# Placing two samples of a feature side by side in ET, and moving six one-hots from VectorE to ScalarE

### What is the reference?

```python
e = jnp.stack([tbl_f[ids[:, f]] for f in range(27)], axis=1)   # 512 x 27 x 128
z = jnp.einsum('bfd,bgd->bfg', e, e)[:, TRIL_I, TRIL_J]        # 512 x 351
h = jnp.concatenate([z, dense_ctx], axis=1)                    # 512 x 367
h = jnp.maximum(h @ W_top1 + b_top1, 0.0)                      # 367 -> 512
h = jnp.maximum(h @ W_top2 + b_top2, 0.0)                      # 512 -> 256
y = h @ W_top3                                                 # 256 -> 1
```

### Which lines change?

ET's order becomes pair of samples, slot, place in the pair, so that two samples of one slot are neighbours in memory. PE's products read slots at a step of two words, and the host's order of samples within a tile changes to match. For features 1, 4, 7, 8, 10 and 11 of the looked-up ones, ACT makes two one-hots instead of one, and DVE six. The counts that hold gathers back are restated for the new numbers. The ids go ahead of the first half table in the DMA queue; tables are issued one feature earlier in relation to the rows of ids, and the weights of the layers later. On PE (and in ACT's copies) turn 11 moves behind the fourth quarter of tile 1 and the first turn of Z.

```diff
-COMPARED = [n - 1 for n in CHUNKS]
+TWO = (1, 4, 7, 8, 10, 11)
+COMPARED = [n - 2 if f in TWO else n - 1 for f, n in enumerate(CHUNKS)]
+FOUND_AT = [0, *accumulate(n - m for n, m in zip(CHUNKS, COMPARED))]
...
-ONEHOTS_BEFORE = {n: min(COMPARED_AT[N_LOOK], (7 * n - 18) // 3) for n in range(4, 40)}
-CHUNKS_BEFORE = {n: CHUNK_AT[N_LOOK] - 9 + 3 * (n - 40) for n in range(40, 43)}
+ONEHOTS_BEFORE = {n: COMPARED_AT[(n - 3) // 3] + 1 + n % 3 * 2 for n in range(4, 39)}
+CHUNKS_BEFORE = {n: CHUNK_AT[N_LOOK] - 12 + 3 * (n - 39) for n in range(39, 43)}
...
-        distance = sb("distance", [P, batch], F16)
+        distance = sb("distance", [P, 2, batch], F16)
...
-        ET = sb("ET", [P, batch, SLOTS])
+        ET = sb("ET", [P, batch // NEAR, SLOTS, NEAR])
...
-            sp.dma_start(half(tbl[:, 0, :], 0), half(looked[0], 0)).then_inc(half_in[0], DMA)
             sp.dma_start(ids_all[:, :, :], ids_rows.rearrange("(t p) f -> p t f", t=TILES)).then_inc(ids_in, DMA)
-            sp.dma_start(half(tbl[:, 0, :], 1), half(looked[0], 1)).then_inc(half_in[1], DMA)
+            for h in range(2):
+                sp.dma_start(half(tbl[:, 0, :], h), half(looked[0], h)).then_inc(half_in[h], DMA)
...
             load_table(2)
+            sp.wait_ge(tbl_in[1], DMA)
+            load_table(3)
             for f in range(3, N_LOOK):
                 load_row(f)
-                load_table(f)
+                if f + 1 < N_LOOK:
+                    load_table(f + 1)
...
-                if 6 <= f < 6 + len(k1):
-                    load_w1(f - 6)
-                if 9 <= f < 9 + 2:
-                    load_w2(f - 9)
+                if f >= N_LOOK - len(k1):
+                    load_w1(f - N_LOOK + len(k1))
+            for h in range(2):
+                load_w2(h)
...
-                        first = t * P + 64 * h + 2 * (r * STEPS + n)
-                        two = ET[:, first:first + 2, :]
+                        pair, place = divmod(r * STEPS + n, NEAR)
+                        first = (t * P + 64 * h) // NEAR + 2 * pair
+                        two = ET[:, first:first + 2, :, place]
...
-            turn(11)
             products(1, 3)
             turn_z(0)
+            turn(11)
...
-            return ET[:, t * P:(t + 1) * P, at:at + size], ps_x[n % 2][:, 0:size, :].rearrange("d f p -> d p f")
+            return (ET[:, t * P // NEAR:(t + 1) * P // NEAR, at:at + size, :],
+                    ps_x[n % 2][:, 0:size, :].rearrange("d f (q s) -> d q f s", s=NEAR))
...
-            make_onehot(0, 0, 3)
+            make_onehot(0, 0, 2)
             subtract_first(0)
+            make_onehot(0, 2, 4)
             subtract_first(1)
-            make_onehot(0, 3, COMPARED[0])
+            make_onehot(0, 4, COMPARED[0])
...
             def last_onehot(f):
-                at = CHUNK_AT[f] + COMPARED[f]
-                number = VOCAB_AT[f] + COMPARED[f]
...
+                for c in range(COMPARED[f], CHUNKS[f]):
+                    act.activation(distance[:, c - COMPARED[f], :], ids_row[:, f % ROWS, :], ACT.Abs,
+                                   bias=vocab[:, VOCAB_AT[f] + c:VOCAB_AT[f] + c + 1], scale=-1.0).then_inc(distance_ready, 1)
+                for c in range(COMPARED[f], CHUNKS[f]):
+                    at = CHUNK_AT[f] + c
+                    act.wait_ge(distance_ready, FOUND_AT[f] + c - COMPARED[f] + 1)
+                    if at >= ONEHOTS:
+                        act.wait_ge(chunk_done, at - ONEHOTS + 1)
+                    act.activation(onehot[:, at % ONEHOTS, :], distance[:, c - COMPARED[f], :], ACT.Relu, bias=1.0,
+                                   scale=-1.0).then_inc(onehot_act, 1)
...
-                act.copy(ET[:, :, f], ps_l[f % 2][:, 0:batch]).then_inc(et_l, 1)
+                act.copy(ET[:, :, f, :], ps_l[f % 2][:, 0:batch].rearrange("d (q s) -> d q s", s=NEAR)).then_inc(et_l, 1)
...
-    order = [32 * (2 * (p // 64) + p % 2) + p % 64 // 2 for p in range(P)]
+    order = [32 * (2 * (p // 64) + p % 4 // 2) + 2 * (p % 64 // 4) + p % 2 for p in range(P)]
```

More of the change, by code:

```diff
@@ L33 @@
 TILES = 4
+NEAR = 2
 TURNS = TILES * GROUPS
@@ L191, in load_row @@
                     sp.wait_ge(onehot_ready, COMPARED_AT[f - ROWS + 1])
-                    sp.wait_ge(onehot_act, f - ROWS + 1)
+                    sp.wait_ge(onehot_act, FOUND_AT[f - ROWS + 1])
                 sp.dma_start(ids_row[:, f % ROWS, :], ids_look[f, :, :]).then_inc(row_in[f % ROWS], DMA)
@@ L289, in look_up @@
                     else:
-                        pe.wait_ge(onehot_act, f + 1)
+                        pe.wait_ge(onehot_act, FOUND_AT[f] + c - COMPARED[f] + 1)
                     pe.matmul(ps_l[f % 2][:, 0:batch], high[:, f % HIGHS, c, :], onehot[:, at % ONEHOTS, :],
@@ L593, in _ @@
             dve.memset(Z[:, :, n_in:len(k1) * P], 0.0).then_inc(edge_ready, 1)
-            dve.memset(ET[:, :, FEATURES:SLOTS], 0.0).then_inc(edge_ready, 1)
+            dve.memset(ET[:, :, FEATURES:SLOTS, :], 0.0).then_inc(edge_ready, 1)
             dve.wait_ge(vocab_ready, 1)
-            make_onehot(0, 0, 3)
+            make_onehot(0, 0, 2)
             subtract_first(0)
+            make_onehot(0, 2, 4)
             subtract_first(1)
-            make_onehot(0, 3, COMPARED[0])
+            make_onehot(0, 4, COMPARED[0])
             for f in range(1, N_LOOK):
@@ L654, in last_onehot @@
             def last_onehot(f):
-                at = CHUNK_AT[f] + COMPARED[f]
-                number = VOCAB_AT[f] + COMPARED[f]
                 act.wait_ge(row_in[f % ROWS], (f // ROWS + 1) * DMA)
                 if f:
-                    act.wait_ge(onehot_act, f)
+                    act.wait_ge(onehot_act, FOUND_AT[f])
                 else:
                     act.wait_ge(vocab_ready, 1)
[L663 to L669, removed]
+                for c in range(COMPARED[f], CHUNKS[f]):
[8 more added lines that the diff above has]
+                                   scale=-1.0).then_inc(onehot_act, 1)
             def keep_looked_up(f):
                 act.wait_ge(chunk_done, CHUNK_AT[f + 1])
-                act.copy(ET[:, :, f], ps_l[f % 2][:, 0:batch]).then_inc(et_l, 1)
+                act.copy(ET[:, :, f, :], ps_l[f % 2][:, 0:batch].rearrange("d (q s) -> d q s", s=NEAR)).then_inc(et_l, 1)
             def keep_turned(n):
@@ L775, in _ @@
             keep_turned(10)
-            keep_turned(11)
             keep_products(1, 3)
             keep_zt(0)
+            keep_turned(11)
             pack(1)
```

### What did one profiled run look like?

The page is one execution under the profiler, slowest core; times in us unless marked ns, Lnnn a source line. Parts: engine busy times, 40 slices in busy tenths (PEclk is TensorE's granted clock), DMA queues, the critical chain, the costliest instruction groups (busy, mean ns, idle before and its releaser), DMA issues.

```text
span 109.3 us, 2434 instructions
## 1 busy us (share of the span) xinstructions
PE 97.3 (89%) x936; PEld 79.1 (72%) x936; DVE 74.8 (68%) x157; ACT 62.9 (58%) x110; POOL 67.8 (62%) x74
## 2 busy tenths in 40 slices
PE   4959899989999769999999999289999985999993
PEld 4846577656776558888768999169888845999991
DVE  5597999999999999999993257607654140662131
ACT  5263797988837994999971455537640131363210
POOL 3187777887777878777787777767788850000000
DMA  2879968969588798781211122212221210000000
GB/s 39 269 245 373 336 165 226 279 140 378 163 316 306 210 343 283 271 315 41 54 48 48 48 66 60 57 48 54 56 57 50 57 48 0 6 6 0 0 0 1
DMA packets 8621, 14.92 MB, mean 136 GB/s; under 512 B 3557, under 2 KB 4069, under 8 KB 8610
## 3 DMA queue, kind: packets, MB, share of 16 engines
q1 hardware_dynamic: 6546, 10.57, 28.2%
q0 software_dynamic: 1920, 3.94, 14.2%
q10 hardware_dynamic: 144, 0.26, 0.7%
HBM read 14.76 MB, written 0.00 MB: 135 GB/s over the span
## 4 chain that ended last, share of the span: by engine, by line
PE 49%; POOL 18%; DMA 15%; issue 7%; DVE 6%; POOLq 1%; ACT 1%; SPq 0%
POOL X L267 16%; PE ps_l L291 14%; PE ps_l L293 13%; DMA X<-in_tbl,ids_all 9%; PE ps_g L335 5%; PE ps_x L308 3%; DMA ids_all<-in_ids 3%; DVE low L515 3%; DMA early<-in_tbl 3%; DVE onehot L534 3%; PE ps_l L375 3%; PE ps_x L375 2%; PE ps_x L392 2%; PE ps_l L335 2%; PE ps_l L392 2%
## 5 line engine op out<-in xcount | busy, mean ns | idle before, releaser
L267 POOL DMA_INDIRECT X<-in_tbl,ids_all x60 | 65.4, 1090 | 20.8 <-issue 13.3
L291 PE MATMUL ps_l<-onehot,high 128*128 128x512 f32 x96 | 39.0, 406 | 2.9 <-DVE low L523 1.5
L534 DVE TENSOR_SCALAR onehot<-ids_row,vocab 128x512 fp32r<-128x512 int32 x84 | 38.1, 503 | 2.4 <-DMA ids_row<-in_ids_look 1.2
L293 PE MATMUL ps_l<-onehot,low 128*128 128x512 f32 x96 | 37.8, 393 | 0.0
L291 PEld LDWEIGHTS ps_l<-onehot,high 128*128 128x128 f32 x96 | 18.0, 187 | 12.6 <-DVE onehot L534 4.1
L293 PEld LDWEIGHTS ps_l<-onehot,low 128*128 128x128 f32 x96 | 18.1, 188 | 1.9
L645 ACT CAST high<-early 128x1024 fp32r<-128x1024 f32 x11 | 11.7, 1063 | 9.1 <-DMA early<-in_tbl 9.1
L674 ACT COPY ET<-ps_l 128x512 f32<-128x512 f32 x12 | 13.3, 1112 | 3.2 <-PE ps_l L293 3.2
L308 PE MATMUL ps_x<-ident,X 128*128 128x128 f32 x60 | 9.5, 278 | 5.0 <-DMA X<-in_tbl,ids_all 5.0
L515 DVE TENSOR_TENSOR low<-early,high 128x1024 fp32r<-128x1024 f32 x11 | 13.4, 1219 | 0.7 <-ACT high L645 0.7
L308 PEld LDWEIGHTS ps_x<-ident,X 128*128 128x128 f32 x60 | 6.9, 140 | 7.8 <-DMA X<-in_tbl,ids_all 6.2
(11 more groups left out here) (58 smaller groups left out, 74.2 us busy)
## 6 DMA issues: line engine op xcount, KB each, us to landing
early<-in_tbl SPq DMA_DIRECT2D x11, 512.0 KB, 4.5
ids_row<-in_ids_look SPq DMA_DIRECT2D x11, 256.0 KB, 3.6
w<-in_W_top SPq DMA_DIRECT2D x4, 256.0 KB
X<-in_tbl,ids_all POOLq DMA_INDIRECT x60, 3.0
early<-in_tbl SPq DMA_DIRECT2D x2, 256.0 KB, 3.7
ids_row<-in_ids_look ACTq DMA_DIRECT2D x1, 256.0 KB, 4.0
w<-in_W_top SPq DMA_DIRECT2D x1, 248.0 KB
ids_all<-in_ids SPq DMA_DIRECT2D x1, 54.0 KB, 3.7
```

The costliest lines, as they stand in the source:

```text
L267: pool.indirect_dma_start(out=X[:, t % 2, at, :], out_offset=None, in_=tables[f][:, :], in_offset=bass.IndirectOffsetOnAxis(ap=ids_all[:, ...
L291: pe.matmul(ps_l[f % 2][:, 0:batch], high[:, f % HIGHS, c, :], onehot[:, at % ONEHOTS, :], start=(c == 0), stop=False)
L293: pe.matmul(ps_l[f % 2][:, 0:batch], low[:, f % RING, c, :], onehot[:, at % ONEHOTS, :], start=False, stop=(c == CHUNKS[f] - 1)).then_inc( ...
L534: dve.tensor_scalar(onehot[:, at % ONEHOTS, :], ids_row[:, f % ROWS, :], vocab[:, VOCAB_AT[f] + c:VOCAB_AT[f] + c + 1], None, ALU.is_equal ...
```

### How long did it take before?

| what | us |
|---|---|
| time, median of 3 runs (lowest to highest) | 112.14 (111.27 to 112.84) |
| the profiled execution's own time | 111.1 |
| its span | 109.3 |
| busy PE / DVE / ACT / POOL | 97.3 / 74.8 / 62.9 / 67.8 |
| DVE's 11 subtractions (low), busy and mean | 13.4, 1.219 |
| PE: a matrix product of a look-up in the chain of waits | 0.23 |
| PE: a turn of four features in the chain of waits | 0.44 |
| look-ups on PE, first start to end | 6.78 to about 59.8 |

### What was predicted before the run?

VectorE, almost without gaps, was taken to set the gathers' pace, and the last gather the end. Gathers some 2.5 us earlier plus 0.3 us for ids first made about 2.8 us less: 109.3 us, range 106.9 to 111.9.

### Did it help?

The edit saved 3.4% of the run time.

The kernel took 107.74 us (median of 10 executions, 107.39 to 109.16) where the kernel before took 111.98 us (10 executions, 110.95 to 113.33). The ratio is 0.966, with a 95% interval of 0.962 to 0.970. The profiled execution took 107.58 us with a span of 105.8 us, against 109.3, so 3.5 us less.

The account below looks back on a forecast made before the run.

Parts of the forecast that it names:

- the move of turn 11: On TensorE and in ScalarE's copies: turn 11 placed later, counted as nothing in the forecast.
- The path: End of the kernel: it hangs on gathers, the last one's landing releasing the final turn about 19 us before the end.
- the lock: Look-ups: GpSimd's long gather overlaps VectorE's subtraction, its extra 0.5 us a collision locking gathers to VectorE's 4.43 us period.
- The term for the one-hots: Look-ups: six one-hots off VectorE, 0.45 us each, 2.7 us; period about 4.2 us, gathers some 2.5 us earlier.
- the opening: Start of the DMA queue: ids first gives perhaps 0.3 us more.
- the faster copies: ScalarE's twelve copies into ET: from 1.11 us to near 0.56, giving back up to 6.6 of 8.1 us added.
- its slower case: ET's copies stay at 1.1 us and stepped reads stretch products by 2 us: about 116 us; slower by over 2% 0.09.
- ScalarE's sum per feature: Look-ups: ScalarE needs near 4.1 us a feature, or about 4.6 us if ET's copies stay at 1.1 us.
- The stepped reads: TensorE's products reading ET at a step: priced at zero, as no row showed one.
- The sum: Whole kernel: about 2.8 us less, 109.3 us; faster by over 2% 0.57, within 2% 0.34.

### Why was the prediction right, and where it was not?

**The main cause.** The kernel is faster because the indirect gathers of the look-up stage end 4.0 us earlier: the last one starts at 84.16 us instead of 88.17, and the span is 105.8 us instead of 109.3. Between the gathers of the look-ups POOL waits for nothing that the profile shows; a gather that VectorE's subtraction overlaps takes up to 1.53 us instead of 0.94, and so the gathers run in step with VectorE. VectorE's last subtraction started at 51.20 us instead of 53.89, of which 0.75 us is an earlier start (the subtraction of table 1 at 8.79 us instead of 9.54) and 1.94 us are the one-hots that it no longer makes in between. The first gather clear of that last subtraction followed it by 3.63 us instead of 4.94, since the gathers had won one place against the subtractions. The three sum to 4.0 us. In each of the five profiled executions with that place the distance is 3.62 or 3.63 us, though the first gather started anywhere from 4.12 to 5.54 us: the gathers' own start is not what counts.

Two parts of the change make it up. With ScalarE's second one-hots alone undone, the last gather came 1.91 us later and the span was 107.3 us. With the queue of loads and VectorE's order of the first feature alone undone, it came 2.15 us later and the span was 108.0 us. The two sum to 4.06 us, against the 4.01 us to be explained. That leaves nothing at the gathers for the move of turn 11 (a turn on TensorE, put behind other products), which was not undone by itself.

**The path was named rightly.** The prediction said that the end hangs on the last gather's landing, and that gathers are locked to VectorE's period, whose fullness sets the pace. Both stand for this change. With the waits on one-hot counts removed the gathers kept their pace (last gather at 84.69 us, against 84.16), so the lock lies in the overlap of instructions and not in the program's waits. In step, a gather that meets the subtraction ends 0.8 us behind it, which ties three gathers to each feature. A shorter period helps only while that step is kept: with eleven subtractions replaced by multiplications, 0.53 us shorter each, VectorE was done 3.8 us sooner and the first gather clear of them started 0.9 us later.

Why such an overlap holds a gather is beyond what the rows show by themselves. The Trainium skill, page "SBUF — State Buffer", section "Who interferes with whom", says that VectorE and GpSimd share one pair of ports as an exclusive lock, taken by a VectorE instruction with two SBUF inputs against GpSimd work that reads SBUF, and by one-input instructions in a two-port mode. The trace agrees as far as it goes: the subtraction with two inputs held gathers to 1.53 us, and the one-input multiplication that took its place, 0.69 us for 1024 elements, held them up to 1.61 us. That a gather counts as work that reads SBUF, and that the multiplication ran in a two-port mode, no run here shows.

**The term for the one-hots was nearly right.** It was put at about 2.5 us of earlier gathers for 2.7 us of VectorE's time. One one-hot is worth 0.39 us of period, not 0.45, and the sixth is made behind the last subtraction, where it holds nothing back: 5 x 0.39 = 1.95 us, measured 1.91. Of this 0.4 to 0.5 us was lost in the tail, where VectorE's block transposition starts 0.47 us after its last input instead of 0.09. That loss is in every run in which ScalarE makes the second one-hots and in neither of the two in which it doesn't; why was not found. One thing goes with it: in all six executions with the loss the last 8 KB fetch of instructions on queue q14 comes 0.65 us behind the start of the last transposition (94.1 us in the kernel after), in the two others 12 us ahead of it (84.9 us in the kernel before); that it is the cause is not shown.

**The term that was mis-sized is the opening.** "ids first in the queue gives perhaps 0.3 us more" was far too low. Undoing all of the opening and the loads cost 2.15 us. With the ids alone put back to second place, VectorE's last subtraction and the last gather both came 1.1 us later, and the gathers kept their place; the medians of that run and the kernel after lie 0.7 us apart. The rest, 1.06 us, comes with the remainder of that part, and it is the lost place (1.24 us, with the last subtraction 0.19 us earlier). The traces point to the halves of the first subtraction, which the change sets apart by one-hots, though this was not tried apart from the later order of loads: with them back to back the second gather took 1.63 us, the fourth then began 0.38 us behind the start of table 1's subtraction and took 1.66; with them apart both took 0.94, the fourth having begun 0.31 us ahead of that subtraction. I had looked at the lock in the steady stage only. A gather that slips through unheld at the start keeps its lead of a place against all later subtractions.

**ET's new layout did not do what the sum used it for.** The prediction made the faster copies (1.11 us down to 0.61, as forecast) the condition for ScalarE to take the one-hots, and its slower case, about 116 us, rested on their failing together with longer products. With ET put back to single words the copies took 1.11 us, and the profiled span was 105.9 us against 105.8. ScalarE was then busy for 43.2 of the 45 us between 10 and 55 us (39.4 with the faster copies), and its delay never reached the gathers. The step that failed is ScalarE's sum per feature, about 4.6 us, as a new period of the stage: that sum was too large, as at VectorE's 4.24 us a feature on average ScalarE still had time left, and the gathers, which set the end, followed VectorE. The stepped reads, priced at zero, cost 0.1 us a tile (4.06 us of tile 3's products against 3.94).

The sum, 2.8 us less, stands against 3.5 us between the profiled spans and 4.24 us between the medians. It put the opening 1.9 us too low and the one-hots 0.6 us too high, and it did not have the 0.5 us lost in the tail. The path was read rightly; that the sum came this near is in part luck, since these errors offset each other.

### What carries over to other kernels?

When an engine shows the same idle time ahead of each instruction but its durations repeat in a pattern, look for the instruction of another engine under the long ones: the pace may be set by overlap, and then neither fewer waits nor a shorter instruction of the other engine need help. Count such holds over the whole stage, the first instructions included, since a place won at the start lasts. And before an engine's saved time goes into a sum, follow it to the path that sets the end; here halving twelve copies moved nothing.

### What was not expected of the hardware?

In the kernel after, TensorE began the look-ups at the lower of its clock's two levels (1.2 and 2.4 GHz) by its own pace: products of 512 columns followed each other every 0.43 us from 6.25 to 10.85 us and every 0.23 us behind, though the granted clock of that stretch stands as 1.00. With all loads and VectorE's first feature as before they also ran at 0.43 us for a while, from 8.16 to 11.15 us, and there the granted clock stood at 0.50. It is not ET's layout: with ET in single words the products ran at 0.23 us from the start, behind the same filling products, but so they did in three of the runs with ET in pairs; the run with multiplications began slowly as the kernel after did. What sets it off was not found. A row of each, after first (start us, us, instruction):

```profile
7.24 0.63 PE L299 MATMUL ps_l<-onehot,high 128*128 128x512 f32 x1
```

```profile
6.65 0.40 PE L299 MATMUL ps_l<-onehot,high 128*128 128x512 f32 x1
```

Some 2 us of TensorE's time went there, at no cost to the end: both kernels have their last gather within 0.12 us of each other.

ScalarE's copy of 512 words into ET takes 1.11 us where each word stands alone, 128 bytes from the next, and 0.61 us in pairs. A pair is thus nearly as good as the runs of eight words in the copies of the gathered features (0.59 us for those of 512 words, without the smaller ones in the group of 0.56).
